# Four PSUM banks for the scores and three for the max pass, instead of three and four

## The chip, the cores and the metric

The kernel runs on one core of one Trainium2 chip. The metric is the device time of one execution in microseconds. Before the change three runs took 726.94, 727.05 and 729.79 us, median 727.05.

## What is computed

```python
xn = layernorm(x)                        # x: 4 x 1024 x 128, fp32
q, k, v = heads(xn @ Wq + bq), heads(xn @ Wk + bk), heads(xn @ Wv + bv)   # 16 heads of 8
attn = q @ k.T / sqrt(8) + alibi         # 1024 x 1024 for each of 4 x 16 heads
p = softmax(where(causal, attn, min))
attention = (p @ v) @ Wo + bo
logits = xn @ Wr                         # 8 experts, top 2, softmax of the two
ffn = sum over the two experts of weight * (silu(xn @ Wg[e]) * (xn @ Wu[e])) @ Wd[e] / sqrt(12)
out = x + attention + ffn
```

## The kernel before, in words

The kernel is written by hand: each engine has its own instruction list, and the engines wait for one another's semaphores. There is no planner; the order of each list is the order of the work. It has three stages: layer norm and projections, attention, and a mixture of experts.

Attention goes over G = 16 groups g, each of four heads of one batch element. A group needs two passes over its scores. The max pass computes queries by keys in bf16 (`chunk`, L1368); VectorE takes the maximum of each row straight from PSUM (`read_chunk`, L1145 with the causal bias, L1150 without). The maxima are then transposed by TensorE (`transpose_maxima`, L1379), negated by ScalarE (`negate_maxima`, L848), split into three bf16 parts by GpSimd (`split_maxima`, L683 to L690) and put by three DMAs of SP as extra rows into the query stack `qs` (`place_maxima`, L504). That is done twice for a group, for the early (hf = 0) and the late (hf = 1) half of the queries. The second pass computes keys by queries with those rows in it (`scores`, L1397), ScalarE takes the exponential from PSUM into one of four probability buffers (`exponentials`, L875), GpSimd zeroes the triangle of diagonal blocks (`affine_select`, L735), and TensorE multiplies by the values in fp32 (`products`, L1415) into PSUM bank 6.

Both passes of a group fill a PSUM bank of 512 columns 38 times (`FILLS`; one to four heads in a fill). `CHUNKS` lists the fills of the max pass and `SCORES` those of the second, each with its unit u of 12, first head and number of heads. Units 0 to 3 of the second pass are diagonal blocks of the early queries (fills 0 to 10), units 4 to 7 and 8 to 11 belong to the late ones (fills 11 to 37).

TensorE's list for group g has 38 turns i. Turn i issues max fill i of group g+1, then score fill i + `AHEAD` (of group g, or of g+1 when that is past 37), at i = 1 the transpose of group g's late maxima, at i = 18 that of group g+1's early maxima, and the products of unit u where `PRODUCTS_AT[u]` is i: units 0 to 11 at turns 5, 7, 10, 14, 18, 23, 27, 31, 37, 37, 37 and 40, the last being turn 2 of the next group. TensorE waits in this order:

- a max fill or a transpose, for the reader of what its bank held `len(TURN_BANKS)` turns earlier (`wait_bank`). Max fills and transposes take the banks of `TURN_BANKS` in rotation, in the order of `turns_in_order`;
- score fill j, for exponential j - `len(SCORE_BANKS)` of its bank (L1391), and if it is the first of units 0 or 4 (j = 0 and 11), for the DMAs of the maxima of its half (`s_mrow`, L1388);
- products of a diagonal unit, for GpSimd's `affine_select`; of another unit, for the exponential.

ScalarE goes through the exponentials in the same order. The first exponential of a unit also waits for the products of the unit four before it, which free its probability buffer. After exponential 4 comes the negation of the late maxima, after exponential 5 of a later group the copy of the last output half (`take_out`), after 18 that of this group's first half, after 21 the negation of the next group's early maxima. GpSimd's list has `split_maxima(g, 1)` behind the `affine_select` of unit 0 and ahead of that of unit 1. SP issues the maxima's DMAs between stores of results, loads of expert weights, and the loads of `qs` and `ks` for group g+2, which wait for score fills 26 and 37. In groups 0 to 4 VectorE also does routing work between its fills (`ROUTING_AT`), in groups 4, 8 and 12 a reciprocal, and in groups 6, 10 and 14 a multiplication of 1024 columns.

In the last group there is no max pass of a next one; output projections (L1429) take its place at six turns.

Of the kernel before, what the change touches and what calls it, by code (L numbers as in the profile page):

```python
# [53 lines left out]

SCORE_BANKS = (0, 1, 2)
TURN_BANKS = (3, 4, 5, 7)
PROBS = 4


# [53 lines left out]
SCORES = bank_fills(lambda u: HALF - prob_unit(u)[2])  # L115
FILLS = len(CHUNKS)
assert len(SCORES) == FILLS
AHEAD = 3
FIRST_MATMULS = 110


# [96 lines left out]
def build(nc, x, Wq, bq, Wk, bk, Wv, bv, Wo, bo, Wr, Wg, Wu, Wd, out):  # L218
# [10 lines left out]
    with ctx:  # L229
        def sb(name, shape, dt=fp32):  # L230
            return ctx.enter_context(nc.sbuf_tensor(name, shape, dt))
# [32 lines left out]
        causal_sb = sb("causal_sb", [P, HALF])  # L264
        junk = {i: sb(f"junk{i}", [P, HALF], bf16) for i in TURN_BANKS}
        ident = sb("ident", [P, P])
# [139 lines left out]
        def bank_of(*turn):  # L406
            return TURN_BANKS[place_of[turn] % len(TURN_BANKS)]

# [3 lines left out]
        def read(*turn):  # L412

            return reader_of[turn[0]], read_count[turn]

        def wait_bank(eng, *turn):

            n = place_of[turn] - len(TURN_BANKS)
            if n >= 0:
# [4 lines left out]
        def score_bank(g, j):  # L424
            return SCORE_BANKS[(g * FILLS + j) % len(SCORE_BANKS)]

# [854 lines left out]
        def _(pe):  # L1281
# [100 lines left out]
            def scores(g, j):  # L1382

                u, h, heads = SCORES[j]
                hf, kt, q0, diagonal = prob_unit(u)
                n = HALF - q0
                if h == 0 and u in (0, 4):
                    pe.wait_ge(s_mrow[u // 4], (g + 1) * PARTS * 16)  # L1388
                before = g * FILLS + j - len(SCORE_BANKS)
                if before >= 0:  # L1390
                    pe.wait_ge(s_exp, before + 1)  # L1391

                pieces = [(ROWS_DIAG, q0, q0 + P)] * diagonal + [(ROWS, q0 + P * diagonal, HALF)]
                for k in range(heads):
                    for rows, lo, hi in pieces:
                        if lo < hi:
                            last = nc.tensor.matmul(ps[:, score_bank(g, j), k * n + lo - q0:k * n + hi - q0],  # L1397
                                                    ks[g % 2][0:rows, kt // QT, h + k, (kt % QT) * P:(kt % QT + 1) * P],
                                                    qs[g % 2][0:rows, hf, h + k, lo:hi], start=True, stop=True)
                last.then_inc(s_score, 1)  # L1400
# [45 lines left out]
            pe.wait_ge(s_v, 2 * B)  # L1446
            for j in range(AHEAD):
                scores(0, j)
# [10 lines left out]
            for g in range(G):  # L1459
                ahead = g + 1 < G  # L1460
                for i in range(FILLS):
                    j = i + AHEAD
                    if ahead:
# [27 lines left out]
            pe.wait_ge(s_exp, FILLS * G)  # L1491
            for turn in turns[-len(TURN_BANKS):]:
                pe.wait_ge(*read(*turn))
# [60 lines left out]
```

## Time and profile before

| | us |
|---|---|
| median of 3 runs | 727.05 |
| profiled execution | 724.15 |
| its span, first to last instruction | 722.4 |
| group 0 starts its first turn | 68.66 |
| group 15 starts its first turn | 473.32 |
| expert stage starts | 503.5 |
| TensorE busy | 675.4 |
| VectorE busy | 566.7 |
| ScalarE busy | 421.7 |

Times of the profile count from the start of the span. A matmul row gives its start, its length and, in brackets, for how long the engine was idle before it and what ended this; matmuls are pipelined, so rows overlap, and starts say more than ends. Neighbouring instructions of one kind are merged in the timeline (x4 is four of them). The weight loads of TensorE have rows of their own (PEld); they run beside matmuls.

### The profile page before, as it was taken

Reading aid. Unit: us, or ns where it says so; the run is one execution under the profiler, and the core shown is the slowest. Engines: PE = TensorE matmul, PEld = TensorE weight load, DVE = VectorE, ACT = ScalarE, POOL = GpSimd, SP = SyncE. Lnnn points to the kernel's source line nnn. Section 1 sums busy time; section 2 is a strip of 40 time slices with the busy share of each in tenths; the row PEclk is TensorE's granted clock in tenths of the full one; section 3 lists DMA queues with packets and bytes.
Section 4 is the critical chain, followed back from the end, with each engine's and each line's share of the span. In section 5 each row is a group of like instructions: output and inputs, shape, how many; then the busy total and the mean of one; then the engine's idle time right before and its main releaser. Section 6 shows DMA issues by size and latency. Waiting matters only on the chain.

```text
span 722.4 us, 17506 instructions
## 1 busy us (share of the span) xinstructions
PE 675.4 (93%) x5560; PEld 418.9 (58%) x5561; DVE 566.7 (78%) x1761; ACT 421.7 (58%) x876; POOL 315.2 (44%) x446
## 2 busy tenths in 40 slices
PE   8599999999999999999999999989899999999970
PEld 7465344344344344434344434345899999999970
DVE  6877999999999988989988989961576666666635
ACT  4276777777777777767777777757323333333320
POOL 2251563563233675565565565441233333333330
PEclk9699999999999999999999999989999999999995
DMA  8680664563644443555443534312522222222219
GB/s 199 169 217 2 134 134 94 181 132 92 192 114 116 131 116 99 145 133 132 126 117 98 143 85 133 132 41 44 105 45 51 50 48 55 44 50 53 48 34 348
DMA packets 115108, 79.13 MB, mean 110 GB/s; under 512 B 59697, under 2 KB 99121, under 8 KB 114913
## 3 DMA queue, kind: packets, MB, share of 16 engines
q1 hardware_dynamic: 108368, 65.00, 36.9%
q0 software_dynamic: 4608, 9.71, 4.1%
q10 hardware_dynamic: 2064, 3.58, 1.7%
q8 instruction: 36, 0.59, 0.3%
q14 instruction: 32, 0.25, 0.1%
HBM read 45.00 MB, written 32.84 MB: 108 GB/s over the span
## 4 chain that ended last, share of the span: by engine, by line
PE 75%; DMA 7%; POOL 6%; issue 4%; DVE 3%; ACT 2%; SPq 2%; DVEq 0%; POOLq 0%; ACTq 0%
PE ps L1368 16%; PE ps L1506 16%; PE ps L1415 15%; PE ps L1397 15%; PE ps L1516 8%; POOL prob_sb L735 3%; DMA weights<-in_L_attn_x 2%; PE ps L1315 2%; DMA xn_all<-routed 2%; DMA qs<-mt 1%; ACT prob_sb L875 1%; POOL slots L715 1%; PE ps L1302 1%; DMA row_meta<-slots 1%; PE ps L1429 1%
## 5 line engine op out<-in xcount | busy, mean ns | idle before, releaser
L875 ACT ACTIVATE prob_sb<-ps 128x512 f32<-128x512 f32 (+1 forms) x608 | 305.9, 576 | 114.9 <-PE ps L1397 88.8
L1145 DVE CUSTOM_DVE_ANT_0 junk<-ps,causal_sb 128x256 bf16<-128x256 f32 (+3 forms) x512 | 220.3, 484 | 33.2 <-PE ps L1368 29.5
L1397 PE MATMUL ps<-qs,ks 103*128 103x128 bf16 (+4 forms) x1152 | 225.4, 275 | 2.5 <-DMA qs<-mt 1.3
L1368 PE MATMUL ps<-ks,qs 75*128 75x512 bf16 (+3 forms) x768 | 224.0, 329 | 2.3 <-DMA ks<-alibi_parts 1.7
L1415 PE MATMUL ps<-prob_sb,vs 128*32 128x512 f32 (+3 forms) x1536 | 157.8, 498 | 5.4 <-POOL prob_sb L735 5.3
L735 POOL TENSOR_SCALAR_AFFINE_SELECT prob_sb<-prob_sb 128x512 f32<-128x512 f32 x128 | 86.2, 686 | 175.6 <-ACT prob_sb L875 175.6
L1150 DVE TENSOR_REDUCE mx<-ps 128x1 f32<-128x512 f32 x256 | 157.8, 680 | 5.4 <-PE ps L1368 5.0
L1368 PEld LDWEIGHTS ps<-ks,qs 75*128 75x128 bf16 x768 | 70.1, 98 | 125.5 <-DVE mx L1150 44.1
L1506 PE MATMUL ps<-row_out_all,qs 128*128 128x128 f32 x1136 | 138.6, 275 | 2.8 <-DVE qs L1179 2.7
L1397 PEld LDWEIGHTS ps<-qs,ks 78*128 78x128 bf16 (+1 forms) x1152 | 100.8, 98 | 65.9 <-ACT prob_sb L875 10.3
L1506 PEld LDWEIGHTS ps<-row_out_all,qs 128*128 128x128 f32 x1136 | 132.5, 192 | 3.5 <-DVE qs L1179 3.2
L762 POOL DMA_INDIRECT routed<-row_out_all,y_idx x71 | 69.3, 976 | 130.3 <-DVE y_idx L1256 101.2
L1245 DVE TENSOR_TENSOR prob_sb<-ps,prob_sb 128x512 f32<-128x512 f32 x71 | 49.0, 691 | 64.9 <-ACT prob_sb L900 46.5
L906 ACT ACTIVATE row_out_all<-ps,row_meta 128x128 f32<-128x128 f32 x71 | 26.1, 367 | 90.4 <-PE ps L1516 86.3
L1516 PE MATMUL ps<-weights,prob_sb 128*128 x568 | 75.2, 275 | 0.7 <-DVE prob_sb L1245 0.7
L1516 PEld LDWEIGHTS ps<-weights,prob_sb 128*128 128x128 f32 x568 | 69.1, 192 | 1.1 <-issue 1.1
L715 POOL DMA_INDIRECT slots<-xn_all,slot_of x64 | 62.6, 978 | 16.0 <-issue 15.5
L1415 PEld LDWEIGHTS ps<-prob_sb,vs 128*32 128x32 f32 x1536 | 33.5, 108 | 59.2 <-issue 30.9
L900 ACT ACTIVATE prob_sb<-ps 128x512 f32<-128x512 f32 x71 | 42.4, 597 | 37.9 <-PE ps L1506 37.9
L1179 DVE COPY qs<-weights 128x1024 f32 x71 | 49.4, 697 | 5.8 <-issue 1.5
L1188 DVE STREAM_TRANSPOSE row_out_all<-row_x 128x128 f32<-128x128 f32 x71 | 21.4, 302 | 5.4 <-DMA row_meta<-slots 5.4
L683 POOL CAST mt<-row_x 16x128 bf16<-16x128 f32 x32 | 9.9, 311 | 27.0 <-ACT row_x L848 27.0
(145 smaller groups left out, 406.0 us busy)
## 6 DMA issues: line engine op xcount, KB each, us to landing
qs<-q_split SPq DMA_DIRECT2D x96, 96.0 KB
ks<-k_split SPq DMA_DIRECT2D x96, 96.0 KB
results<-ot SPq DMA_DIRECT2D x32, 256.0 KB, 2.4
slots<-padrow SPq DMA_DIRECT2D x9, 520.0 KB, 7.7
row_x<-slots SPq DMA_DIRECT2D x144, 32.0 KB
q_split<-attn SPq DMA_DIRECT2D x10, 256.0 KB, 3.6
weights<-in_L_ffn_Wg SPq DMA_DIRECT2D x8, 256.0 KB
weights<-in_L_ffn_Wu SPq DMA_DIRECT2D x8, 256.0 KB
```

What stands on the lines that cost most here:

```text
L715: pool.indirect_dma_start(slots[:, :], bass.IndirectOffsetOnAxis(ap=slot_of[:, n, r:r + 1], axis=0), xn[:, n, :], None).then_inc(s_scatter ...
L735: nc.gpsimd.affine_select(out=first, in_=first, compare_op=ALU.is_ge, fill=0.0, base=0, pattern=[[0, HG], [1, P]], channel_multiplier=-1). ...
L762: pool.indirect_dma_start(routed[:, :], bass.IndirectOffsetOnAxis(ap=y_idx[s % 4][:, :], axis=0), y_out[s % 2][:, :], None).then_inc(s_rou ...
L875: nc.scalar.activation(prob[u % PROBS][:, h:h + heads, 0:n], ps[:, score_bank(g, j), 0:heads * n].rearrange("p (c t) -> p c t", c=heads), ...
L1145: ins = nc.vector.tensor_tensor_reduce(out=junk[bank][:, k * n:(k + 1) * n], in0=src, in1=causal_sb[:, HALF - n:HALF], scale=1.0, scalar=N ...
L1150: ins = nc.vector.tensor_reduce(dst[:, at:at + 1], src, AX.X, ALU.max)
L1179: nc.vector.tensor_copy(wgu[s % 2][:, :].rearrange("p (w x) -> p w x", w=2), both[:, :, bass.ds(e * HID, HID)]).then_inc(s_wgu, 1)
L1368: last = nc.tensor.matmul(ps[:, bank_of("chunk", g, i), k * n:(k + 1) * n], qs[g % 2][0:ROW_MAX, qt // QT, h + k, (qt % QT) * P:(qt % QT + ...
L1397: last = nc.tensor.matmul(ps[:, score_bank(g, j), k * n + lo - q0:k * n + hi - q0], ks[g % 2][0:rows, kt // QT, h + k, (kt % QT) * P:(kt % ...
L1415: last = nc.tensor.matmul(ps[32 * h:32 * h + 32, 6, q0:HALF], vs[g % 2][:, kt, h, :], prob[u % PROBS][:, h, 0:HALF - q0],  start=(kt == 0) ...
L1506: last = nc.tensor.matmul(ps[:, 2 * w + s % 2, j * P:(j + 1) * P], wgu[s % 2][:, at:at + P], row_t[s % 2][:, :], start=True, stop=True)
L1516: last = nc.tensor.matmul(ps[:, 6 + s % 2, 0:C], hid[s % 2][:, j * P:(j + 1) * P], wd_sb[:, bass.ds(e * HID + j * C, C)], start=(j == 0), ...
```

## The change

```diff
-SCORE_BANKS = (0, 1, 2)
-TURN_BANKS = (3, 4, 5, 7)
+SCORE_BANKS = (0, 1, 2, 3)
+TURN_BANKS = (4, 5, 7)
 PROBS = 4
...
-AHEAD = 3
+AHEAD = 4
```

Bank 3 goes from the rotation of the max pass to that of the scores. Turn i then issues score fill i + 4 in place of i + 3, and before group 0's first turn four score fills are issued in place of three. The waits of both rotations follow from the lengths of the two lists, as does the scratch tile `junk`, of which there is one for each bank of `TURN_BANKS`. The number of instructions and their shapes stay.

## Rows read from the trace of the kernel before

**Rows 1.** The page: busy us (share of the span) and instructions

```profile
PE 675.4 (93%) x5560; PEld 418.9 (58%) x5561; DVE 566.7 (78%) x1761; ACT 421.7 (58%) x876; POOL 315.2 (44%) x446
```

**Rows 2.** Busy time by stretch, one group of heads each; columns in the first row

```profile
core 0: us, PE busy (x) PEld busy (x) DVE busy (x) ACT busy (x) POOL busy (x), PEclk, DMA share, GB/s
202.88:229.94 27.06, 26.56 (x223) 11.41 (x219) 25.02 (x92) 20.02 (x43) 8.36 (x17) 1.00 0.45 119
229.94:257.35 27.41, 26.35 (x222) 11.54 (x219) 25.45 (x82) 19.97 (x43) 17.32 (x25) 1.00 0.40 111
365.53:391.81 26.28, 26.28 (x222) 11.53 (x219) 23.58 (x81) 19.97 (x43) 15.19 (x25) 1.00 0.39 115
```

**Rows 3.** Waits of the weight loader, 38 to 480 us: total us, times, longest

```profile
PEld ps L1415 <- ACT prob_sb L875: 10.9, 41, 0.4
...
PEld ps L1397 <- ACT prob_sb L875: 6.2, 26, 0.8
```

**Rows 4.** Timeline of TensorE, turn 7 of group 7: start, length, instruction

```profile
261.93 0.39 PE L1397 MATMUL ps<-qs,ks 103*128 103x128 bf16 x4
262.25 0.85 PE L1415 MATMUL ps<-prob_sb,vs 128*32 128x384 f32 x8
263.04 0.39 PE L1368 MATMUL ps<-ks,qs 75*128 75x256 bf16 x2
263.26 0.38 PE L1397 MATMUL ps<-qs,ks 78*128 78x512 bf16 x1
```

**Rows 5.** Timeline of ScalarE, GpSimd and SP, late maxima of group 7

```profile
256.41 2.57 ACT L875 ACTIVATE prob_sb<-ps 128x512 f32<-128x512 f32 x5 [1.51 <-PE ps L1415]
258.87 0.25 ACT L848 ACTIVATE row_x<-ps 16x128 f32<-16x128 f32 x1
...
259.26 0.28 POOL L683 CAST mt<-row_x 16x128 bf16<-16x128 f32 x1
...
261.01 0.59 SPq L504 DMA_DIRECT2D qs<-mt  x1
```

**Rows 6.** The line L504, all its 96 DMAs

```profile
DMA to landing us min/median/max: 1.6/1.7/3.3
```

**Rows 7.** Timeline of TensorE, turns 7 and 8 of group 5

```profile
207.56 0.39 PE L1397 MATMUL ps<-qs,ks 103*128 103x128 bf16 x4
...
209.56 0.39 PE L1397 MATMUL ps<-qs,ks 78*128 78x512 bf16 x1 [0.50 <-DMA qs<-mt]
```

**Rows 8.** Timeline of TensorE, product of turn 7 in group 6

```profile
235.97 0.53 PE L1415 MATMUL ps<-prob_sb,vs 128*32 128x384 f32 x4 [1.06 <-POOL prob_sb L735]
```

**Rows 9.** Group 15: timeline of TensorE, then stretches (columns as in rows 2)

```profile
480.58 1.14 PE L1415 MATMUL ps<-prob_sb,vs 128*32 128x384 f32 x8 [2.10 <-POOL prob_sb L735]
481.66 0.61 PE L1397 MATMUL ps<-qs,ks 78*128 78x512 bf16 x1
...
478.09:481.66 3.57, 1.47 (x15) 0.38 (x12) 2.17 (x4) 0.60 (x1) 3.42 (x6) 0.91 0.04 12
481.66:484.46 2.80, 2.80 (x16) 0.79 (x13) 0.00 (x0) 1.57 (x3) 0.04 (x1) 0.50 0.24 89
484.46:487.50 3.04, 3.04 (x12) 1.95 (x10) 0.69 (x1) 1.20 (x3) 0.00 (x0) 0.50 0.00 0
```

**Rows 10.** Timeline of TensorE and VectorE, turn 18 of groups 6 and 2

```profile
242.71 0.27 PE L1379 MATMUL ps<-ident,mx 128*16 128x128 f32 x1
...
242.40 0.68 DVE L1150 TENSOR_REDUCE mx<-ps 128x1 f32<-128x512 f32 x1
...
134.67 0.27 PE L1379 MATMUL ps<-ident,mx 128*16 128x128 f32 x1
...
133.85 0.67 DVE L1150 TENSOR_REDUCE mx<-ps 128x1 f32<-128x512 f32 x1
...
134.44 0.67 DVE L1150 TENSOR_REDUCE mx<-ps 128x1 f32<-128x512 f32 x1
```

**Rows 11.** Timeline of TensorE and VectorE, turn 37 of group 2

```profile
146.69 0.28 PE L1368 MATMUL ps<-ks,qs 75*128 75x128 bf16 x2
...
146.51 0.55 DVE L1145 CUSTOM_DVE_ANT_0 junk<-ps,causal_sb 128x384 bf16<-128x384 f32 x1
```

## The prediction

> **What bounds the kernel now.** I read the busy shares and slices of the page first. TensorE is busy 93% of the span, VectorE 78% [rows 1]. Then the busy time by stretches, cut at the first max matmul of each group of heads [rows 2]: in the group from 365.53 us TensorE is busy 26.28 of 26.28 us at granted clock 1.00, VectorE 23.58, ScalarE 19.97. So from group 0 to group 14 each microsecond in which TensorE stands still is a microsecond of the kernel, and neither of the other two engines has to be sped up. Two fillings, max and score, of 512 columns each follow one another every 0.44 us, which no wait lengthens. What could still be won is TensorE's standing time: other groups of [rows 2] last 27.06 and 27.41 us against 26.28.
>
> Of the waits, those put down to exponentials on the weight-load rows look large, 6.2 us before scores and 10.9 us before products [rows 3]; but these are pauses of the weight loader, beside matmuls that run on. In a group whose matmuls fill 26.28 of 26.28 us they cost nothing.
>
> I number turns i = 0 to 37 within a group g; a turn issues max fill (g+1, i), then a score fill.
>
> **Part 1: scores four fills ahead, four banks.** No instruction is added. Before, turn i issues score fill i+3 and waits for exponential i; after, it issues fill i+4 and waits for exponential i again. The bank wait is the same index, and ScalarE has one fill more in hand. It gains nothing on TensorE where the turns already follow without a pause. I take 0.3 us for the last group, where one such wait stood, and 0 elsewhere; bounds 0 and the 17.1 us of [rows 3].
>
> But two score fills wait for something else: fill 0 and fill 11, the first of each half, wait for the DMAs that put the negated maxima into the query stack. Fill 11 was issued in turn 8 and is now in turn 7, and turn 7 ends with a product of 384 columns. In group 7 [rows 4] turn 7's scores start at 261.93, the product at 262.25, and fill 11 at 263.26: its place moves forward by 263.26 - 261.93 = 1.33 us. Is the data there? The chain [rows 5]: the last products of the group before release ScalarE at 256.41, five exponentials and then the negation at 258.87, GpSimd's split from 259.26, and SP's third DMA of the maxima at 261.01, after the split's last step. These DMAs land in 1.7 us at the median, 3.3 at most [rows 6], so at 262.7. TensorE would be at fill 11 at 261.93: it now waits about 262.75 + 0.05 - 261.93 = 0.87 us. Behind it in TensorE's queue stand the product of turn 7 and max fill 8, for which VectorE waits, so nothing goes on beside it.
>
> Does the chain start earlier too? Exponentials 0 to 2 start when the products free the probability buffer, as before. Exponential 3 now finds its scores ready and starts one exponential pitch (0.49 us) after exponential 2, not at 258.00 but at 257.87; so exponential 4, the negation, the split and the landing come 0.13 us earlier. Net wait 0.74 us. Bounds: 0.87 (no advance) and 0.44 (the whole turn of 0.44 us gained).
>
> Over the groups: seven ordinary ones (2, 3, 4, 7, 8, 11, 12) differ by when the chain starts, 0.5 to 1.1 us; I take group 7's 0.74 for each: 5.2 us. In five (0, 1, 5, 9, 13) fill 11 already starts as the data lands, even a turn later: group 5 waits until 209.56, and turn 7's scores stood at 207.56 [rows 7]; group 9 is alike, 317.73 and 315.94. There the landing stays, and the whole 1.33 us of work that used to lie under the wait is moved behind it: 1.33 - 0.13 = 1.2 each, 6.0 us. In three (6, 10, 14) the product of turn 7 waits for GpSimd anyway, 1.06 us by its row [rows 8], which is longer than the new wait: 0. In group 15 TensorE was idle for 2.10 us before that product, and fill 11 started at 481.66 as its maxima landed [rows 9]; the product of 1.1 us used to run within this wait and now follows it: +1.0. Sum 12.2 us. Fill 0 moves from turn 35 to 34. Its maxima are transposed in turn 18, at 242.71 in group 6 [rows 10], and turn 34 of that group comes some 10 us later; the same chain took 6.3 us from 256.41 on. Nothing. SP reloads the stacks for group g+2 after score fills 26 and 37, which come one turn sooner: its loads move forward, and no row waits for them less.
>
> The Trainium skill, page DMA: Bandwidth & Descriptors, section Anatomy of one DMA — SWDGE (gpsimd) path, gives about 2.0 us fixed cost for a DMA, most of it the write receipt (its fit is of DMAs that GpSimd issues; these come from SP). The median landing of 1.7 us here is a little below; with 2.0 the wait in the seven ordinary groups would be 0.3 longer, an estimate of +2.1 us in all.
>
> **Part 2: three banks for the max pass.** Max fill n may start when n-3 is read, not n-4. The tightest place is turn 18, where the transpose of the early maxima takes a turn of its own. In group 6 it starts at 242.71, while VectorE reads the fill three turns back from 242.40 for 0.68 us, to 243.08 [rows 10]. The closest that a transpose follows a read is 0.15 us: group 2's starts at 134.67, and the fill four turns back was read from 133.85 for 0.67, to 134.52. So it would start at 243.23: 0.52 us later. VectorE sits 0.60 us per fill against TensorE's 0.44 in this stretch, so the earlier shortfalls (turns 13 to 18) are inside this one, not added to it. In group 2 the next read begins at 134.44 and takes 0.67, so the transpose would start at 135.26: 0.60 us. Groups 0 to 4, where routing work rides on VectorE, at 0.60: 3.0; groups 5 to 14 at 0.52: 5.2. Sum 8.2. After it TensorE does 1 us of products, VectorE catches up, and no later fill is short by more than 0.02 us, except at turn 37 in groups 2 and 4, where a routing step has delayed VectorE: in group 2 fill 37 starts at 146.69 and the fill three turns back is read from 146.51 for 0.55 us, to 147.06 [rows 11], and with 0.06 until the matmul starts that is 0.43 us later. Group 4 alike at 0.47, groups 0 and 1 at 0.05 each: 1.0. The same happens in groups 8 and 12 but lies under a DMA wait there. Turn 2's short bank (0.23 us) is swallowed by part 1's wait in turn 7. Bounds of part 2: 0 (VectorE faster than it reads) and, if nothing overlaps, 8.2 + 1.0 + 15 x 0.23 = 12.7.
>
> **Sum.** 12.2 + 8.2 + 1.0 - 0.3 = 21.1 us on the profiled execution's 724.15 (span 722.4 and 1.75 around it): 745.3. The runs shown have median 727.05; the same share gives 748.
>
> **Rivals.** (a) The clock. The groups of [rows 2] ran at clock 1.00, the one from 229.94 us with its pause of 1.06 us [rows 8] too; after the pause of 2.10 us in group 15 two stretches, 2.80 and 3.04 us from 481.66 on, were granted 0.50, the 1.2 GHz level, and the 3.57 us before them 0.91 [rows 9]. New waits of 1.6 to 1.9 us in groups 1, 5, 9, 13 lie between. That makes some 6.4 us at half clock (0.09 x 2 x 3.57 = 0.6, and 5.8), of which half is lost: 3.2 us a time, 13 for four, 761 us. For: the row of group 15; against: all shorter pauses. 0.12. The Trainium skill, page TensorE: Matmul & The Clock Gate, section A second HAM failure mode: psum-queue depth-cycling, warns of just this, a TensorE that idles briefly as it turns through banks and swings between the two clocks; the rows at 1.00 with four banks do not show it yet.
> (b) The maxima come as early as they are wanted, because ScalarE runs ahead everywhere: part 1 costs nothing, part 2 stays: 727.05 + 9.2 = 736. Against: ScalarE's start at 256.41 is released by products, not scores. 0.08.
> (c) Faster: the place is the wait for exponentials before scores and products. If the rows of [rows 3] were true pauses of TensorE, the fourth score bank would take away up to 6.2 + 10.9 us: 710. It decides if maxima also land 0.87 us sooner, so that fill 11 does not wait. Against: 26.28 of 26.28 us busy. 0.03.
> (d) No change: both new waits fall into time that TensorE already lost elsewhere in the group. Groups 6, 10 and 14 show such time, the others have next to none. 727, 0.03.
>
> **How the numbers follow.** The forecast, 748, has 0.72 with its own range 742 to 754; something slower that I have not named 0.02. Within 0.5% is about what a measurement of this kernel can tell from no change. Slower 0.72 + 0.12 + 0.08 + 0.02 = 0.94, same 0.03, faster 0.03. The range goes from between (b) and the forecast, 740, to where one to three groups lose their clock, 760.
>
> **What would show it.** In the profile after: score fill 11 in turn 7 waits for the maxima's DMA, 0.7 us in most groups and 1.6 to 1.9 in groups 1, 5, 9, 13, and the product follows it; the transpose of turn 18 starts 0.5 us later; groups of 26.3 us become 27.5; VectorE's idle time grows, its busy time does not; the expert stage after the last group keeps its length. Wrong if TensorE's turn 7 shows no such wait, if the exponentials begin earlier than the products that free them, or if the granted clock falls below 1.00 before group 15.

## The result, and the profile after

The changed kernel takes 772.97 us (767.32 to 779.14, four runs) against 727.0 us (725.38 to 729.79) of the kernel before: ratio 1.0602, 95% interval 1.0533 to 1.0671. It is slower, as forecast, but by 46 us and not by 21; 773 lies outside the range of 740 to 760. Ratios compare fast runs alone (the run of 779.14 us is a slow one), so they differ a little from the quotient of two medians. The profiled execution has a span of 771.1 us against 722.4.

Busy shares of the page, then TensorE's granted clock in 40 slices, of the kernel after:

```profile
PE 712.5 (92%) x5560; PEld 419.7 (54%) x5561; DVE 575.1 (75%) x1761; ACT 431.1 (56%) x876; POOL 314.8 (41%) x446
PEclk9699999895996999997999999998999999999995
```

TensorE executes the same 5560 matmuls, yet is busy 712.5 us where it was busy 675.4 [rows 1]: 37 us of the 49 us of longer span are busy time. The digits 8, 5, 6 and 7 in the clock line, from the eighth slice on, say where most of it is: in four places between groups 0 and 14 TensorE ran below full clock. Not all of it is clock, however. Rows of pipelined matmuls overlap (0.39 us long, 0.22 apart, at 263.04 and 263.26 in [rows 4]), so a wait shorter than the overlap shows as busy time and not as idle time. Groups 0 to 14 before the change, after it, and in e1 below, which only takes the bank from the max pass (TensorE alone: length, busy time, granted clock, DMA share, GB/s):

```profile
68.66:473.32 404.66, 397.41 (x3265) 1.00 0.48 125
69.33:521.46 452.13, 434.28 (x3265) 0.94 0.41 112
70.98:487.52 416.54, 408.11 (x3266) 1.00 0.44 122
```

e1 is busy 10.7 us longer than the kernel before with both at clock 1.00. The changed kernel is busy 36.9 us longer. VectorE too is busy 8 us longer.

By stretches, one group of heads each (columns as in [rows 2]), groups 3, 5 and 11 after:

```profile
160.29:198.27 37.98, 36.55 (x222) 13.29 (x219) 27.16 (x86) 21.77 (x43) 13.73 (x20) 0.73 0.38 86
227.68:262.30 34.62, 33.01 (x222) 12.82 (x218) 25.60 (x86) 21.21 (x43) 8.48 (x17) 0.80 0.31 88
409.77:437.33 27.56, 27.11 (x222) 11.17 (x219) 23.61 (x81) 20.25 (x43) 15.35 (x25) 1.00 0.38 109
```

Groups 5 and 11 are also in [rows 2]. Group 11 went from 26.28 to 27.56 us; the forecast was 26.28 + 0.74 + 0.52 = 27.54. Group 5 went from 27.06 to 34.62 at a mean clock of 0.80, group 3 to 37.98 at 0.73. Group 7, 27.60 after 26.29, is as near. Plain groups like these are as forecast, and a few others hold most of the rest.

The two forecast waits. First the timeline of TensorE in turn 7 of group 7, which starts at 290.51 (start, length, instruction, in brackets the idle time before it), with ScalarE's and SP's part of the chain, as in [rows 4, 5]:

```profile
295.00 0.39 PE L1397 MATMUL ps<-qs,ks 103*128 103x128 bf16 x4
295.83 0.39 PE L1397 MATMUL ps<-qs,ks 78*128 78x512 bf16 x1 [0.28 <-DMA qs<-mt]
296.15 0.85 PE L1415 MATMUL ps<-prob_sb,vs 128*32 128x384 f32 x8
289.57 2.45 ACT L875 ACTIVATE prob_sb<-ps 128x512 f32<-128x512 f32 x5 [2.05 <-PE ps L1415]
294.04 0.59 SPq L504 DMA_DIRECT2D qs<-mt  x1
```

Fill 11 now stands ahead of the product, and the product starts at 296.15, 5.64 us into its group, where it started at 262.25 - 257.35 = 4.90 us: 0.74 later, the forecast figure. The five exponentials take 2.45 us in place of 2.57 [rows 5], the 0.13 us that the forecast gave the chain. The bracket shows only 0.28 us of the wait, because the row before it overlaps it; the starts show the whole.

In turn 18 the transpose of the early maxima, in group 11 before and after:

```profile
377.17 0.27 PE L1379 MATMUL ps<-ident,mx 128*16 128x128 f32 x1
```

```profile
422.64 0.27 PE L1379 MATMUL ps<-ident,mx 128*16 128x128 f32 x1
```

It starts 11.64 us into the group (365.53) before and 12.87 us (409.77) after, 1.23 later. The product of turn 7 starts at 370.43 and 415.38 in this group, 0.71 later, so turn 18 adds 0.52, the forecast figure.

All waits of TensorE's matmuls between 69 and 521 us (us in total, times, longest):

```profile
PE ps L1397 <- DMA qs<-mt: 8.7, 14, 1.9
PE ps L1368 <- DVE mx L1145: 4.4, 12, 1.3
PE ps L1368 <- DVE mx_late L1145: 1.9, 3, 0.7
```

Idle waits come to 15 us, against 7.2 us in the kernel before. What the forecast lacked is in the stretches of group 3 and the first of group 5 (TensorE alone), with the pauses ahead of them:

```profile
160.29:170.93 10.64, 9.23 (x81) 1.00 0.58 130
170.93:191.41 20.48, 20.46 (x72) 0.50 0.32 69
235.79:249.44 13.65, 13.65 (x53) 0.50 0.11 34
170.10 0.39 PE L1368 MATMUL ps<-ks,qs 75*128 75x512 bf16 x1 [0.84 <-DVE mx L1145]
234.21 0.39 PE L1397 MATMUL ps<-qs,ks 78*128 78x512 bf16 x1 [1.48 <-DMA qs<-mt]
```

After a pause of 0.84 us (and one of 0.23 in turn 7, 4.5 us earlier) the clock of group 3 stands at 0.50, the 1.2 GHz level, for 20.48 us, in which TensorE is busy for 20.46. Group 5 has 13.65 us of it behind a pause of 1.48, group 9 13.65 us behind 1.94, group 2 6.83 us behind 1.26. The kernel before has no such stretch from group 0 to group 14.

And one thing on VectorE and GpSimd that the change does not name, in group 2; first after, TensorE at turn 11, VectorE's routing step and GpSimd's subtraction:

```profile
137.95 0.39 PE L1368 MATMUL ps<-ks,qs 75*128 75x512 bf16 x1 [1.26 <-DVE mx L1145]
135.22 2.00 DVE L1085 TENSOR_SCALAR rs<-rs 128x32 f32<-128x32 f32 x1
135.04 2.13 POOL L661 TENSOR_TENSOR weights<-weights,attn 128x1024 f32<-128x1024 f32 x1
```

The same two instructions before the change:

```profile
129.58 0.42 DVE L1085 TENSOR_SCALAR rs<-rs 128x32 f32<-128x32 f32 x1
129.93 2.13 POOL L661 TENSOR_TENSOR weights<-weights,attn 128x1024 f32<-128x1024 f32 x1
```

VectorE's step on 32 columns takes 2.00 us in place of 0.42. It starts 0.18 us behind GpSimd's subtraction instead of 0.35 us ahead of it, and ends with it (137.22 and 137.17). Counted from the start of group 2 (122.29 and 127.62), the subtraction comes 0.22 us sooner and VectorE's step 0.31 us later. Its operands are not shared with GpSimd's. VectorE then reads the max fills late, and with three banks TensorE pauses 1.26 us, the pause behind which the clock of group 2 falls. In group 3 VectorE's step of that turn takes 1.58 us in place of 0.42, in the same way.

### The profile page after: what moved, and what is told of

It reads as the page before. It is cut to its first block, busy times and chain, and to the rows that moved or that the text cites. A ratio compares the mean times of both kernels' runs of the same rounds, so it can differ in the third digit from the quotient of the medians.

```text
span 771.1 us, 17506 instructions
## 1 busy us (share of the span) xinstructions
PE 712.5 (92%) x5560; PEld 419.7 (54%) x5561; DVE 575.1 (75%) x1761; ACT 431.1 (56%) x876; POOL 314.8 (41%) x446
## 4 chain that ended last, share of the span: by engine, by line
PE 66%; DMA 9%; DVE 8%; POOL 6%; issue 6%; SPq 3%; ACT 2%; DVEq 0%; POOLq 0%; ACTq 0%
PE ps L1506 15%; PE ps L1368 14%; PE ps L1415 13%; PE ps L1397 12%; PE ps L1516 7%; DVE junk L1145 4%; DMA qs<-mt 3%; POOL prob_sb L735 3%; DMA weights<-in_L_attn_x 2%; PE ps L1315 2%; POOL slots L715 2%; DMA xn_all<-routed 1%; ACT prob_sb L875 1%; PE ps L1302 1%; DMA row_meta<-slots 1%
## 5 line engine op out<-in xcount | busy, mean ns | idle before, releaser
L875 ACT ACTIVATE prob_sb<-ps 128x512 f32<-128x512 f32 (+1 forms) x608 | 312.2, 580 | 147.5 <-PE ps L1397 110.9
L1397 PE MATMUL ps<-qs,ks 103*128 103x128 bf16 (+4 forms) x1152 | 235.9, 284 | 12.9 <-DMA qs<-mt 12.0
L1368 PE MATMUL ps<-ks,qs 75*128 75x512 bf16 (+3 forms) x768 | 236.0, 345 | 8.6 <-DVE mx L1145 4.4
L1150 DVE TENSOR_REDUCE mx<-ps 128x1 f32<-128x512 f32 x256 | 160.8, 683 | 31.7 <-PE ps L1368 31.4
L1415 PE MATMUL ps<-prob_sb,vs 128*32 128x512 f32 (+3 forms) x1536 | 164.7, 518 | 0.2 <-POOL prob_sb L735 0.2
L1397 PEld LDWEIGHTS ps<-qs,ks 78*128 78x128 bf16 (+1 forms) x1152 | 105.4, 100 | 73.2 <-DMA qs<-mt 16.2
```

The costliest lines, as they stand in the source:

```text
L875: nc.scalar.activation(prob[u % PROBS][:, h:h + heads, 0:n], ps[:, score_bank(g, j), 0:heads * n].rearrange("p (c t) -> p c t", c=heads), ...
L1150: ins = nc.vector.tensor_reduce(dst[:, at:at + 1], src, AX.X, ALU.max)
L1368: last = nc.tensor.matmul(ps[:, bank_of("chunk", g, i), k * n:(k + 1) * n], qs[g % 2][0:ROW_MAX, qt // QT, h + k, (qt % QT) * P:(qt % QT + ...
L1415: last = nc.tensor.matmul(ps[32 * h:32 * h + 32, 6, q0:HALF], vs[g % 2][:, kt, h, :], prob[u % PROBS][:, h, 0:HALF - q0],  start=(kt == 0) ...
```

## The experiments

The theory after the result: (A) the two waits are as forecast and cost some 17 to 20 us at full clock; the remaining 26 to 29 us come from half clock behind the longer pauses, and from the routing step that is caught behind GpSimd's subtraction. Rivals: (B) the bank that the max pass lost costs most of it, directly; (C) the clock falls for a reason that has nothing to do with pauses, such as this instruction stream itself.

Lengths in us of the stages in the profiled execution of each kernel; * marks a mean clock below 1.00 in the groups shown:

| stage | before | after | e1 | e2 | e5 | e6 | e7 | e8 | e9 | e11 |
|---|---|---|---|---|---|---|---|---|---|---|
| group 1 | 26.8 | 29.3 | 27.8 | 28.2 | 28.2 | 29.3 | 27.8 | 28.7 | 29.3 | 28.2 |
| group 2 | 27.0 | 32.7* | 28.8 | 27.6 | 28.0 | 32.6* | 28.0 | 28.7 | 29.9 | 31.2* |
| group 3 | 26.5 | 38.0* | 27.4 | 27.3 | 27.6 | 29.0 | 27.2 | 27.8 | 34.9* | 30.7* |
| group 5 | 27.1 | 34.6* | 27.1 | 37.3* | 27.9 | 28.7 | 27.7 | 28.8 | 28.5 | 26.8 |
| group 9 | 26.8 | 35.1* | 27.1 | 28.5 | 29.4 | 28.7 | 27.6 | 28.8 | 28.3 | 26.9 |
| group 11 | 26.3 | 27.6 | 27.1 | 27.1 | 27.7 | 28.8 | 27.3 | 28.9 | 27.6 | 26.3 |
| group 13 | 26.7 | 27.6 | 27.5 | 38.0* | 35.4* | 27.8 | 28.3 | 27.9 | 35.3* | 26.6 |
| groups 0 to 14 | 404.7 | 452.1 | 416.5 | 437.2 | 430.3 | 434.7 | 417.7 | 428.3 | 441.0 | 416.2 |
| span | 722.4 | 771.1 | 734.1 | 757.8 | 749.6 | 752.6 | 736.4 | 750.7 | 760.8 | 734.7 |

### e1: the max pass loses its bank, nothing else

On the kernel before:

```diff
-TURN_BANKS = (3, 4, 5, 7)
+TURN_BANKS = (4, 5, 7)
```

> The kernel before with TURN_BANKS = (4, 5, 7) alone: bank 3 lies idle, scores stay at three banks and three fills ahead. Theory 1 (two small waits, then the clock): no pause of TensorE over 0.9 us is added in most groups, so the granted clock stays at 1.00 up to group 15; the transpose of turn 18 costs 0.5 to 0.6 us a group (8.2 in all), turn 37 about 1.0, and turn 2's 0.2 to 0.3 us a group is not hidden (3.5): +13 us, about 740, ratio 1.018. Theory 2 (the max pass starves: nearly all of the 46 us is the lost bank): 765 to 775, ratio 1.05 or more, with half clock in groups 2, 3, 5 and 9 as in the changed kernel.

Measured: 738.72 us (735.92 to 738.87), ratio 1.0203 (1.0146 to 1.026). Group 11 of e1 (columns as in [rows 2]):

```profile
376.75:403.84 27.09, 26.94 (x222) 11.04 (x219) 23.61 (x81) 20.15 (x43) 15.23 (x25) 1.00 0.38 113
```

Clock 1.00 here, and in all groups up to 14. Group 11 becomes 0.81 us longer, which is 0.52 of turn 18 and about the 0.23 of turn 2 that the forecast let part 1 swallow. The lost bank costs 11.9 us over groups 0 to 14, a quarter of the change. (B) falls.

In group 15 e1 has the same pause that the forecast's price of half clock was read from [rows 9]. The pause, and the stretch behind it (TensorE alone):

```profile
494.77 0.53 PE L1415 MATMUL ps<-prob_sb,vs 128*32 128x384 f32 x4 [2.10 <-POOL prob_sb L735]
494.77:520.00 25.23, 24.60 (x216) 1.00 0.18 44
```

Here no half clock follows. The group takes 27.6 us, against 30.1 in the kernel before.

### e3: four score banks, but scores three fills ahead

On the changed kernel:

```diff
-AHEAD = 4
+AHEAD = 3
```

> The changed kernel with AHEAD = 3: four score banks and three for the max pass, but scores issued three fills ahead as before. Theory 1: fill 11 is back in turn 8, so the time is that of three max banks alone (e1) within 0.5%, about 740, clock 1.00 to group 15. Theory 2: within 1% of the changed kernel's 773. The gap to the changed kernel is what issuing a fill earlier costs.

Measured: 736.09 us (735.97 to 736.78), ratio 1.0168 (1.0111 to 1.0225). That is e1 with one score bank more, and the spans are the same within 0.3 us (734.4 and 734.1): the fourth score bank buys nothing that shows. All above 2% comes with the fourth fill ahead.

### e2: only the wait is moved

On the kernel before, with its banks and its three fills ahead. Turn 7 now waits for the late maxima ahead of its score fill:

```diff
+                    if i == 7:
+                        pe.wait_ge(s_mrow[1], (g + 1) * PARTS * 16)
```

> The kernel before, with one wait more: in turn 7, ahead of its scores, TensorE waits for the late maxima's DMAs, which it waits for in turn 8 anyway. Banks and order stay. Theory 1: the wait of part 1 alone, 0.87 us in ordinary groups and 1.33 net in groups 0, 1, 5, 9, 13, 0 in 6, 10, 14 and 1.1 in 15: +14 us at full clock. Pauses of 1.7 to 2.0 us in groups 5, 9, 13 and 1 pull the clock to half there as they did in the changed kernel's groups 5 and 9 (13.65 us at half each, some 6.8 lost each): 745 to 765 us in all, ratio 1.025 to 1.05. Theory 2 (bank loss): at most the 14 us, clock 1.00, ratio 1.02.

Measured: 762.61 us (759.59 to 772.03), ratio 1.0576 (1.0484 to 1.0667). Group 5, then its half-clock stretch (TensorE alone), then the pauses behind the moved wait in groups 5 and 9:

```profile
209.26:246.60 37.34, 34.48 (x223) 0.77 0.31 86
216.96:234.03 17.07, 17.07 (x69) 0.50 0.15 45
216.96 0.29 PE L1397 MATMUL ps<-qs,ks 103*128 103x128 bf16 x1 [2.86 <-DMA qs<-mt]
337.07 0.34 PE L1397 MATMUL ps<-qs,ks 103*128 103x128 bf16 x3 [2.04 <-DMA qs<-mt]
```

One wait, moved by a turn, makes a tuned kernel 5.8% slower. Where the clock holds it costs what it should: group 11 goes from 26.29 to 27.12, 0.83 us, and the forecast without ScalarE's advance was 0.87. In group 5 the pause of 2.86 us is followed by 17.07 us at 0.50, in all of which TensorE is busy, and group 13 by 20.48 us. So the loss needs neither the banks nor four fills ahead. Yet group 9's pause of 2.04 us has no half clock behind it: a pause of that length makes it possible, not certain.

### e6: the pause is filled with matmuls

On the changed kernel; 12 matmuls of 128 columns (28 in groups 0, 1, 5 and 9) that nothing needs, ahead of the wait for the late maxima:

```diff
+                if h == 0 and u == 4:
+                    for _ in range(LONG_FILLERS if g in (0, 1, 5, 9) else FILLERS):
+                        nc.tensor.matmul(ps[:, score_bank(g, j), 0:P], ones_bf[:, :], ones_bf[:, :],
+                                         start=True, stop=True)
+                if h == 0 and u in (0, 4):
+                    pe.wait_ge(s_mrow[u // 4], (g + 1) * PARTS * 16)
```

> The changed kernel; ahead of the wait for the late maxima in turn 7 TensorE does 12 extra matmuls of 128 columns into the bank that it fills next (28 in groups 0, 1, 5 and 9), some 0.67 us (1.55) at full clock, in time in which it would stand still. Theory 1 (the pause is what brings the clock down): groups 5 and 9 keep 1.00 and take some 28.5 us in place of 34.6 and 35.1; groups 2 and 3 fall as before, since their pause is at turn 11. -13 us, about 760. Rival (the clock falls for another reason, a count or the load of work): half clock in groups 5 and 9 as in the changed kernel, 773.

Measured: 757.17 us (754.46 to 758.34), ratio 1.0457 (1.0416 to 1.0498). Groups 2 and 5, and the place in group 5 (the line numbers shift by the edit):

```profile
126.42:159.06 32.64, 31.45 (x237) 0.90 0.40 120
218.51:247.22 28.71, 28.50 (x250) 1.00 0.38 107
223.39 1.73 PE L1393 MATMUL ps<-ones_bf 128*128 128x128 bf16 x28
224.96 0.38 PE L1402 MATMUL ps<-qs,ks 78*128 78x512 bf16 x1
```

More work, and 14 to 16 us less time (by the medians of e9 and of the result). Groups 5 and 9 take 28.71 us at clock 1.00 where they took 34.62 and 35.08. Group 2, whose pause is at turn 11 and is not filled, still falls to 0.90. Two pauses, of 0.59 and 0.24 us, stand ahead of that. Against (C) this run is weak evidence, as the filling changes the instruction stream too; e9 settles that. And groups 5 and 9 keep their clock in e9 without any filling, so what speaks for the filling is the time: the slowest of these runs (758.34) is faster than the fastest of eight of the changed kernel (762.51).

### e4: the product of turn 7 first

On the changed kernel, so that the product is not behind the wait:

```diff
+                    if i == 7:
+                        products(g, 1)
                     if j < FILLS:
...
-                        if PRODUCTS_AT[u] == i:
+                        if PRODUCTS_AT[u] == i and i != 7:
```

> The changed kernel, but in turn 7 the products of unit 1 are issued ahead of the scores (fill 11) and not behind them. Everything else as changed. Theory 1: the wait for the maxima shrinks by the 0.78 us of the products in each group, to about 0 in ordinary groups and 0.5 to 1.2 in groups 5 and 9; with pauses under 1.3 us there their half clock goes too. -10 us of waits and -13 of clock: about 750, ratio 1.03. Theory 2: no change against 773.

Measured: 759.2 us (756.29 to 764.3), ratio 1.0505 (1.0428 to 1.0582). The routing step, then groups 7 and 1 (TensorE alone):

```profile
L1085 DVE TENSOR_SCALAR rs<-rs 128x32 f32<-128x32 f32 x1 | 2.0, 2003 | 0.0
283.85:311.06 27.21, 27.01 (x222) 1.00 0.40 113
99.62:134.74 35.12, 33.32 (x223) 0.81 0.38 97
```

That is 9 us more than expected. Group 7 is now that of e1 (27.21 against 27.09), and most groups from 5 on are those of e1 within 0.5 us: the first forecast wait is gone. But the routing steps still take 2 us, and half clock comes in groups 1 and 3, behind pauses of 0.92 and 1.24 us at the step's turns. There are two causes, and this edit takes away one of them.

### e5: the routing step one turn earlier

On the changed kernel, the third routing step of groups 0 to 3 moves from turn 8 to turn 7:

```diff
-ROUTING_AT = (2, 5, 8, 25, 28, 31, 34, 38)
+ROUTING_AT = (2, 5, 7, 25, 28, 31, 34, 38)
```

> The changed kernel with VectorE's third routing step of each group moved from turn 8 to turn 7 (ROUTING_AT 8 becomes 7). In the changed kernel these steps took 2.00 us in group 2 and 1.58 in group 3, where they took 0.42 before: they stood until GpSimd's 128x1024 subtraction ended. Theory 1a (the step meets GpSimd, since four fills ahead brings GpSimd's block forward; TensorE then pauses and the clock falls): both steps back to about 0.4 us, groups 2 and 3 at 29.3 and 28.5 us in place of 32.7 and 38.0, at clock 1.00: -13 us, about 759, if groups 5 and 9 still fall. Theory 1b (the clock falls in groups 2 and 3 for the maxima's wait alone, the step is a bystander): groups 2 and 3 stay over 31 us, 770 or more.

Measured: 751.88 us (749.6 to 762.28), ratio 1.0367 (1.0313 to 1.0421). The routing step, groups 2 and 13 (TensorE alone), and the pause in group 13:

```profile
L1085 DVE TENSOR_SCALAR rs<-rs 128x32 f32<-128x32 f32 x1 | 0.7, 657 | 0.0
127.70:155.71 28.01, 27.57 (x225) 1.00 0.47 141
438.18:473.58 35.40, 33.02 (x222) 0.81 0.28 80
445.48 0.39 PE L1397 MATMUL ps<-qs,ks 78*128 78x512 bf16 x1 [2.26 <-DMA qs<-mt]
```

One digit takes 19 to 21 us away (by the medians of e9 and of the result). The step is down to 0.66 us (0.4 had been expected), and groups 2 and 3, 32.67 and 37.98 us after the change, take 28.01 and 27.55 at clock 1.00. Against executions at full clock (29.91 in e9 and 29.04 in e6) this is 1.9 and 1.5 us of it; the rest was clock. Groups 5 and 9, which had been expected to fall, keep their clock. The wait in turn 7 remains: 2.26 us in group 13, and half clock behind it.

### e7 and e8: both repairs, and the repair beside the filling

e7 is e4's diff with e5's, e8 is e6's with e5's:

```diff
-ROUTING_AT = (2, 5, 8, 25, 28, 31, 34, 38)
+ROUTING_AT = (2, 5, 7, 25, 28, 31, 34, 38)
...
+                    if i == 7:
+                        products(g, 1)
```

> The changed kernel with both repairs in the order of work: in turn 7 the products of unit 1 ahead of score fill 11, and the routing step of turn 8 in turn 7. Theory 1: no pause over 1 us but in group 15, clock 1.00 in groups 0 to 14, every group within 0.4 us of the kernel with three max banks alone: 735 to 742, ratio 1.02. If the lost bank did more beside four fills ahead than alone, over 750.

```diff
-ROUTING_AT = (2, 5, 8, 25, 28, 31, 34, 38)
+ROUTING_AT = (2, 5, 7, 25, 28, 31, 34, 38)
...
+                    for _ in range(LONG_FILLERS if g in (0, 1, 5, 9) else FILLERS):
```

> The changed kernel with the routing step in turn 7 and the extra matmuls ahead of the maxima's wait. The waits for the maxima stay as long as they are, only the clock should differ. Theory 1: clock 1.00 in groups 0 to 14 and 28 to 29 us in the first groups, 27.6 in the ordinary ones: 745 to 750, the 21 us that were forecast at full clock. The gap to the changed kernel's 773 is then what the clock and the routing step take. Rival: over 760.

Measured: e7 738.58 us (738.19 to 739.78), ratio 1.0201 (1.0162 to 1.0239); e8 750.14 us (748.62 to 752.41), ratio 1.0348 (1.0305 to 1.039). Group 5 of e7, then of e8 (TensorE alone):

```profile
208.74:236.46 27.72, 27.12 (x222) 1.00 0.39 110
216.58:245.40 28.82, 28.61 (x250) 1.00 0.39 109
```

Neither has half clock from group 0 to 14. e8 keeps both new waits and takes 750, near the forecast of 748, which had been made for full clock. The nearness is in part luck: the kernel before took 724.2 beside e8, so e8 adds 26 us where 21 had been forecast, its fillings are in it, and the long routing step is not. e7 has the change's banks and its four fills ahead and comes out like e1, at 1.020: with the two orders mended, only the lost bank is left to pay. Both repeat closely (1.6 and 3.8 us from lowest to highest against 11.8 of the changed kernel).

### e9: the changed kernel again

The file of the changed kernel with nothing edited, profiled anew.

> The changed kernel once more, for a second profile of it. Theory 1 (a pause of TensorE makes half clock possible, not certain: of the pauses of 1.3 to 2.0 us at turns 7 and 11 some were followed by it and some not): the same waits at the same turns, 0.74 us in ordinary groups, and routing steps of 1.6 to 2.0 us in groups 2 and 3; half clock in two to five of groups 0, 1, 2, 3, 5, 9, 13, but not in the same ones; 765 to 780. Rival (the fall is tied to the instruction stream): exactly groups 2, 3, 5 and 9 again.

Measured: 771.02 us (762.51 to 779.3), ratio 1.0687 (1.0635 to 1.0739). The routing step, and groups 3, 5 and 13 (TensorE alone):

```profile
L1085 DVE TENSOR_SCALAR rs<-rs 128x32 f32<-128x32 f32 x1 | 2.0, 1992 | 0.0
159.74:194.59 34.85, 33.41 (x222) 0.80 0.42 94
223.88:252.40 28.52, 27.11 (x222) 1.00 0.39 108
449.05:484.34 35.29, 33.05 (x223) 0.81 0.28 77
```

The routing step is 2 us again, so that is a property of the order. The half clock is not: here groups 3 and 13 have it, there 2, 3, 5 and 9. That refutes the fixed form of (C), and fits with runs that scatter over 17 us. The pauses of groups 2 and 13:

```profile
140.15 0.39 PE L1368 MATMUL ps<-ks,qs 75*128 75x512 bf16 x1 [1.25 <-DVE mx L1145]
456.21 0.39 PE L1397 MATMUL ps<-qs,ks 78*128 78x512 bf16 x1 [2.12 <-DMA qs<-mt]
```

Two things vary. The pause of group 2 is the same in both profiles, 1.26 and 1.25 us, and half clock followed only one. The wait of group 13 is itself another, 2.12 us here and 0.24 there: SP's queue issues the three DMAs 2.1 us into the group in both, and they land later here. Groups 5 and 9 at full clock here are 6.1 and 6.8 us shorter than above; their pauses are shorter by 0.3 and 0.9, which leaves 5.8 us for each stretch of 13.65 us at half clock.

### e11: the routing step one turn later, in the kernel before

The banks and the three fills ahead stay. In place of moving GpSimd's block forward, the step moves back:

```diff
-ROUTING_AT = (2, 5, 8, 25, 28, 31, 34, 38)
+ROUTING_AT = (2, 5, 9, 25, 28, 31, 34, 38)
```

> The kernel before with the routing step of turn 8 moved back to turn 9: banks, fills and waits as before. There it comes some 0.7 us later, when GpSimd's 128x1024 subtraction has begun (129.93 in group 2). Theory 1a (two engines, one access to SBUF): the step takes 1.2 to 2 us in groups 2 and 3 where it took 0.42, and TensorE pauses for what four max banks don't cover, 0.3 to 1 us in each; +1 to +3 us, and some 7 more for each group in which the clock falls: 727 to 742. Rival (the long step comes of the changed banks or order): the step stays at 0.4 us, 727 within 0.5%.

Measured: 733.22 us (728.89 to 736.58), ratio 1.0108 (1.0062 to 1.0154), slower by less than 2% but clear of no change. The routing step, and group 2 (TensorE alone):

```profile
L1085 DVE TENSOR_SCALAR rs<-rs 128x32 f32<-128x32 f32 x1 | 1.8, 1820 | 0.0
126.25:157.50 31.25, 30.10 (x225) 0.89 0.41 124
```

One digit brings the long step into the kernel before, with a pause of TensorE of 1.05 us and 6.83 us of half clock behind it in groups 2 and 3. So what makes the step long is the order of the two engines, whatever moves it.

### e10: the last group of the kernel before

The same reading pointed to group 15 of the kernel before, where GpSimd was late for the product of turn 7 [rows 9]. VectorE adds the biases there in turns 0 to 3. They move to turns 14 to 17, the copy of the weights to 18, with the waits that this needs (the wait for the output weights goes ahead of VectorE's first max fill, which the cut does not show):

```diff
+BIAS_AT = 14
...
-                    if not ahead and i < B:
-                        add_bias(i)
-                    if not ahead and i == B:
+                    if not ahead and BIAS_AT <= i < BIAS_AT + B:
+                        dve.wait_ge(s_res, sum(at < i for at in PROJECTED_AT))
+                        add_bias(i - BIAS_AT)
+                    if not ahead and i == BIAS_AT + B:
...
+                        dve.wait_ge(s_xbo, min(B, max(0, i - BIAS_AT + 1)))
```

> The kernel before, and in the last group VectorE adds the output bias at turns 14 to 17 and copies the first two experts' weights at turn 18, not at turns 0 to 4. There these long steps met GpSimd's split of the late maxima (its four steps took 0.6 to 1.3 us each against 0.3 to 0.4 in other groups), TensorE stood for 2.1 us and the next 6.4 us ran at half clock. Theory 1a: the split is back to 1.6 us in all, no pause over 1 us, clock 1.00 through group 15: -4 to -6 us, about 722, ratio 0.993. Rival (the pause of group 15 is the DMAs' and projections' doing): no change within 0.5%.

Measured: 720.41 us (717.76 to 723.5, twelve runs), ratio 0.9943 (0.9919 to 0.9966): 0.6% faster than the kernel before, which is little but clear of no change. A step of GpSimd's split of the maxima in group 15, and the group (TensorE alone), before:

```profile
L683 POOL CAST mt<-row_x 16x128 bf16<-16x128 f32 x1 | 1.3, 1267 | 0.0
473.32:503.45 30.13, 27.44 (x223) 0.89 0.13 28
```

and in e10:

```profile
L684 POOL CAST mt<-row_x 16x128 bf16<-16x128 f32 x1 | 0.3, 279 | 0.0
474.24:499.38 25.14, 24.43 (x223) 1.00 0.15 33
```

The cast of 128 columns had taken 1.27 us beside VectorE's bias adds and takes 0.28 without them. It is the same coupling as in group 2 with the roles exchanged. The maxima and the exponentials that GpSimd prepares come sooner, the pause of 2.10 us and the half clock behind it are gone, and the group is 5.0 us shorter. About half of that is the clock, by an estimate: e1, with the pause and without half clock, takes 27.6 us for this group. The profiled span is only 2.4 shorter: groups 0 to 14 gain another 1.0, but the experts take 1.7 more (220.65 against 218.93) and the part ahead of group 0 takes 1.9 more. The part ahead of group 0 differs by as much, 2.2 us, between the two profiles of the changed kernel; what makes the experts longer was not tried.

## Why the prediction was wrong

The direction and both mechanisms were right; the time was not. Point by point:

- **Part 1, the seven ordinary groups: right in five.** The product of turn 7 starts 0.70 to 0.74 us later in groups 3, 7, 8, 11 and 12, for which 0.74 had been forecast, but 0.31 in group 2 and 1.31 in group 4. That the seven add up to the forecast 5.2 us is luck. e2 gives the wait without ScalarE's advance, 0.83 against 0.87.
- **Part 1, the other groups: near in sum.** Groups 5 and 9 are 1.5 and 1.6 us longer in e9, at full clock, against 1.2 + 0.52. Waits of 1.6 to 1.9 us had been forecast for groups 1, 5, 9 and 13; they were 1.29, 1.48, 1.94 and 0.24 in the first profile and 1.04, 1.20, 1.00 and 2.12 in e9, as the landing of the maxima varies. In groups 6, 10 and 14 the product came 0.4 us sooner, and the group was still 0.8 us longer, against 0.52.
- **Part 1, group 15: wrong, small.** +1.0 - 0.3 was forecast, 30.31 - 30.15 = 0.2 came.
- **Part 2: right.** 0.52 in turn 18 of group 11 as forecast; e1 measures the bank alone at 11.9 us over groups 0 to 14, over the forecast of 9.2 but within the bound of 12.7, and shows turn 2's 0.23 to be real and swallowed when part 1 is there.
- **The full-clock sum: right within 3 us, misses of single groups cancelling.** 47.5 us were added to groups 0 to 14. Half clock made up to 24.6 of them (groups 2, 3, 5 and 9, each against the same group at full clock in e9, for group 3 in e6: 32.67 - 29.91, 37.98 - 29.04, 34.62 - 28.52 and 35.08 - 28.31). The long routing steps made 5.5 (groups 0 to 3 against those of e5). That leaves 17.4 for the waits, or 19.1 if the 1.7 us by which the waits of groups 1, 5 and 9 were longer than in the executions compared with count as waits too; 20.4 had been forecast in these groups. e8, which keeps both waits at full clock, adds 23.6 with its fillings.
- **Rival (a), the clock: the step that failed.** It was priced by [rows 9] at 6.4 us of half clock, 3.2 us lost a time, and given 0.12. Stretches in the middle of the kernel are 6.83, 13.65 and 20.48 us long and cost 2.8 to 8.9. Group 15's, 6.83 us by the clock record too, was simply the shortest of these lengths. The row was a matter of chance besides: the same pause of 2.10 us has no half clock behind it in e1. The chance was mis-read too. "All shorter pauses" at 1.00 were a few of about 1.06 us [rows 8] in a kernel that hardly pauses; that was thin ground against four new waits of 1.6 us and more. And the condition "1.6 to 1.9 us" was wrong: here the clock fell behind 0.84, 1.26, 1.48 and 1.94.
- **What the earlier score fill releases, put at nothing: the second step that failed.** The forecast followed the moved fill to TensorE, ScalarE and SP's queue, and left out what ScalarE's earlier exponentials release: GpSimd. Its block with the 128x1024 subtraction starts 0.22 us sooner, and VectorE's step of turn 8 comes 0.31 us later; together they turn the order round. e1, with the lost bank alone, has the step 0.34 us ahead of the subtraction and at 0.42 us. e5 removes it, e11 makes it without the change. The long step costs about 5.5 us by itself and brought groups 2 and 3 a share of the half clock.
- **Rivals (b), (c), (d): rightly low.** e3 measures what (c) rested on: a fourth score bank gains nothing, 734.4 against 734.1.
- **"Wrong if the granted clock falls below 1.00 before group 15"**: it did. Of the other signs, groups of 26.3 us became 27.6 and the experts kept their length (219.28 against 218.93), as forecast; VectorE's busy time grew by 8 us, which had been excluded.

The Trainium skill, page TensorE: Matmul & The Clock Gate, section A second HAM failure mode: psum-queue depth-cycling, says that a TensorE that idles briefly as it cycles its banks swings between the clocks and loses in throughput, though its median matmul is as long as at full clock. The traces agree: 0.38 to 0.39 us a fill at clock 1.00 before and after, and 23 to 25 us lost at half clock between. The forecast quoted it and gave it 0.12.

The page GPSIMD Engine Reference of the Trainium skill, section Specifications, says that GpSimd shares its SBUF interfaces with VectorE, with contention for VectorE's instructions in a two-port mode or with two SBUF inputs. The trace agrees in kind (0.42 to 2.00 us beside a subtraction of 2.13); which of the two cases the step on line 1085 is, no run here shows.

What stays open is which pause brings half clock. It followed 0.59, 0.84, 1.05, 1.26, 1.48, 1.94 and 2.86 us, and did not follow pauses of 1.25, 1.29, 1.94, 2.04 and 2.10; e9 has other groups than the first profile. Every half clock between groups 0 and 14, in all traces, has such a pause ahead of it. No run separates what decides it. That e6 and e8 owe their gain to the filled pause rests on their times more than on single profiles, as groups 5 and 9 kept the clock in e9 too.

## What to carry to other kernels

Price a new pause of a busy TensorE not by its length but by the half clock that may follow: a wait of under 2 us cost up to 9 us here, and it does not come in every execution, so the kernel also scatters. When work is issued further ahead, follow every wait it carries, not only that of its bank, and follow what it releases on each other engine. Put small VectorE steps ahead of GpSimd's long ones, and keep VectorE's bulk adds out of the time in which GpSimd has a chain to feed.

## What the runs showed of the hardware that I had not expected

- TensorE stayed at 0.50 for 20.48 us while busy for 20.46 of them, in a kernel whose next stretch ran at 1.00. Being busy did not end it sooner.
- A VectorE instruction of 0.42 us stood until GpSimd's subtraction ended, 2.00 us; VectorE's reads of the max fills from PSUM kept their 0.41 us beside the same subtraction. The other way round, GpSimd's cast of 128 columns took 1.27 us beside VectorE's adds and 0.28 without.
